# The copy of a scan's carried state into PSUM, moved from VectorE behind the scan to ScalarE ahead of its exponential

## What was changed

The carry of each pair becomes a ScalarE activation with `keep` as its scale. It is placed behind ScalarE's conv steps and ahead of the exponential (`decays`) of the same slot, and has a semaphore of its own, `k_act`, on which TensorE's chunk states of the next pair wait. The first carry, ahead of all blocks, also moves to ScalarE. The scan keeps its place on VectorE.

```diff
-        b_dve = Steps(sem("b_dve"), "carry scan", lead=2)
+        b_dve = Steps(sem("b_dve"), "scan", lead=2)
+        k_act = Steps(sem("k_act"), "carry")
...
-            def carry(j, g):
-                dve.wait_ge(b_dve.sem, b_dve.after("scan", g - 1))
-                v_.tensor_scalar(psN3[:, :, 0], SCR[:, j, :, NC], keep[:, at(g)], None, ALU.mult
-                                 ).then_inc(b_dve.sem, 1)
...
                     if has_back:
                         scan(bb, back, gb)
-                        carry((back + 1) % NP, gb + 1)
                         masked(gb)
...
-            carry(0, 0)
             run_blocks(dve, body)
...
+            def carry(j, g):
+
+                act.wait_ge(b_dve.sem, b_dve.after("scan", g - 1))
+                a_.activation(psN3[:, :, 0], SCR[:, j, :, NC], ACT.Copy, scale=keep[:, at(g)]).then_inc(k_act.sem, 1)
...
                     if has_back:
+                        carry((back + 1) % NP, gb + 1)
                         decays(gb)
...
             act.wait_ge(w_dve.sem, w_dve.after("par", 4))
+            act.wait_ge(zeroed, 2)
+            act.wait_ge(t_dve.sem, t_dve.after("low", 18))
+            carry(0, 0)
             run_blocks(act, body)
...
-                pe.wait_ge(b_dve.sem, b_dve.after("carry", g))
+                pe.wait_ge(k_act.sem, k_act.after("carry", g))
                 pe.wait_ge(b_act.sem, b_act.after("btk", g))
```

## The program it belongs to

```python
xBC = sum((conv_w[:, k] * xp[:, k:k + L, :] for k in range(DCONV))) + conv_b
...
Lmat = jnp.exp(_segsum(Ac))
...
Y_diag = jnp.einsum('bclhn,bcshn,bhcls,bcshp->bclhp', Cc, Bc, Lmat, Xc)
decay_states = jnp.exp(A_cum[..., -1:] - A_cum)
states = jnp.einsum('bclhn,bhcl,bclhp->bchpn', Bc, decay_states, Xc)
...
def step(S, inp):
    s_c, d_c = inp
    prev = S
    S = S * d_c[..., None, None] + s_c
    return (S, prev)
...
Y_off = jnp.einsum('bclhn,bchpn,bhcl->bclhp', Cc, prevs, jnp.exp(A_cum))
y = (Y_diag + Y_off).reshape(b, L, NV, HEADDIM)
```

## Where the time went without the edit

| of the kernel before | value |
|---|---|
| time, median of 3 | 2019.55 us |
| time of the profiled execution | 2019.89 us |
| its span, first to last instruction | 2018.1 us |
| busy: TensorE, VectorE, ScalarE, GpSimd | 84%, 77%, 66%, 55% |
| mean granted TensorE clock | 0.967 |
| carry on VectorE (L521), 256 times, each | 0.25 us |
| scan on VectorE (L516), 256 times, each | 0.45 us |
| idle of VectorE ahead of MM, waiting for LM | 65.4 us in 163 waits |
| idle of VectorE ahead of the scan, waiting for the chunk states | 151.6 us in 136 waits |

### Profiler output for the unedited kernel

One profiled execution on the slowest core, in us unless ns is written; L12 is line 12 of the kernel. 1 busy time (PEld: TensorE's weight loads), 2 busy tenths in 40 slices (PEclk: granted clock), 3 DMA queues, 4 the chain that ended last, 5 costly groups with the idle time before them and its releaser, 6 DMA issues.

```text
span 2018.1 us, 83276 instructions
## 1 busy us (share of the span) xinstructions
PE 1695.6 (84%) x36194; PEld 1341.8 (66%) x36194; DVE 1552.2 (77%) x2854; ACT 1340.3 (66%) x2382; POOL 1112.4 (55%) x998
## 2 busy tenths in 40 slices
PE   2398898989889898989989898898989898898973
PEld 1276776767777676767767676777767677776751
DVE  4477778778787877879787887878787797878673
ACT  3566777677776767776676767667676767766540
POOL 1134475655657465665747566565746556574632
PEclk9599999999999999999999999999999999999985
DMA  4100110202021120202112020202102020211102
GB/s 95 55 26 20 45 46 22 81 16 81 23 74 29 31 71 16 81 21 76 26 46 58 21 76 21 77 24 73 29 23 79 16 81 23 65 27 42 49 15 63
DMA packets 174053, 92.99 MB, mean 46 GB/s; under 512 B 78585, under 2 KB 169466, under 8 KB 173690
## 3 DMA queue, kind: packets, MB, share of 16 engines
q1 hardware_dynamic: 173690, 87.66, 15.6%
HBM read 51.43 MB, written 36.18 MB: 43 GB/s over the span
## 4 chain that ended last, share of the span: by engine, by line
DVE 37%; PE 26%; ACT 17%; POOL 9%; issue 9%; SPq 2%; DMA 1%; DVEq 0%; ACTq 0%; POOLq 0%
PE ps L1335 12%; DVE TAP L508 7%; DVE BC L505 7%; DVE MM L527 5%; POOL BC L867 5%; ACT TAP L1053 4%; ACT BC L1045 4%; PE ps L1318 3%; ACT LM L1063 2%; PE ps L1389 2%; PE ps L1455 2%; DVE SCR L516 2%; PE ps L1405 2%; DVE QM L622 1%; PE ps L1472 1%
## 5 line engine op out<-in xcount | busy, mean ns | idle before, releaser
L867 POOL TENSOR_TENSOR BC<-BC,TAP 128x512 f32<-128x512 f32 x512 | 682.9, 1334 | 705.9 <-DVE TAP L508 702.8
L1335 PE MATMUL ps<-UT,WALL 128*128 128x260 f16 x6912 | 870.6, 276 | 88.2 <-DVE TAP L508 86.1
L1335 PEld LDWEIGHTS ps<-UT,WALL 128*128 128x128 f16 x6912 | 640.1, 98 | 231.6 <-DVE TAP L508 115.6
L1045 ACT ACTIVATE BC<-ps,PAR 128x512 f32<-128x512 f32 x512 | 397.8, 777 | 443.9 <-PE ps L1335 440.9
L505 DVE SCALAR_TENSOR_TENSOR BC<-ps,PAR,BC 128x512 f32<-128x512 f32 x512 | 381.4, 745 | 105.0 <-ACT TAP L1053 101.3
L508 DVE SCALAR_TENSOR_TENSOR TAP<-ps,PAR,TAP 128x512 f32<-128x512 f32 x544 | 403.5, 742 | 0.0
L1053 ACT ACTIVATE TAP<-ps,PAR 128x512 f32<-128x512 f32 x544 | 369.3, 679 | 0.2 <-POOL BC L867 0.2
L516 DVE TENSOR_TENSOR_SCAN SCR<-D,ps 128x144 f32<-128x144 f32 x256 | 115.1, 450 | 152.9 <-PE ps L1367 151.6
L527 DVE TENSOR_TENSOR MM<-ps,LM 128x512 f32<-128x512 f32 x256 | 176.1, 688 | 65.6 <-ACT LM L1063 65.4
L1389 PE MATMUL ps<-BC 64*64 64x64 f32 x8192 | 178.4, 224 | 49.3 <-POOL BC L867 37.3
L1389 PEld LDWEIGHTS ps<-BC 64*64 64x64 f32 x8192 | 143.8, 134 | 110.2 <-POOL BC L867 94.1
(11 more groups left out here) (143 smaller groups left out, 1931.6 us busy)
## 6 DMA issues: line engine op xcount, KB each, us to landing
yo_d<-YSB SPq DMA_DIRECT2D x256, 64.0 KB
LNU<-in_L_attn_u SPq DMA_DIRECT2D x16, 512.0 KB, 6.4
yd_d<-YSB SPq DMA_DIRECT2D x256, 32.0 KB
EU<-ecs_d SPq DMA_DIRECT2D x32, 256.0 KB
YDO<-yo_d SPq DMA_DIRECT2D x128, 64.0 KB
YDO<-yd_d SPq DMA_DIRECT2D x32, 256.0 KB
EU<-in_L_attn_u SPq DMA_DIRECT2D x16, 512.0 KB, 5.5
out<-XRB SPq DMA_DIRECT2D x32, 256.0 KB, 2.3
```

What stands on the lines that cost most here:

```text
L867: g_.tensor_tensor(dst, dst, TAP[tile][:, :], ALU.add).then_inc(f_pool.sem, 1)
L1045: a_.activation(halves(dst), tap(src, 3), ACT.Identity, bias=par[:, 4:5], scale=par[:, 3:4]).then_inc(f_act.sem, 1)
L1335: i = mm(dst, w[:, k, wp, :], utp[:, k, up, cols], start=n == 0, stop=n == KT * len(PARTS) - 1, skip_group_check=quadrant)
```

## On the chip

Slower: a run takes 5.5% more time than it did.

The changed kernel took 2130.12 us (2129.03 to 2136.91, 4 runs) beside 2020.66 us of the kernel before in the same session. The ratio is 1.0548, 95% interval 1.0521 to 1.0575: slower by about 111 us. The profiled execution spans 2127.2 us; the mean granted TensorE clock is 0.966 and was 0.967, so the clock doesn't explain it.

What follows compares the result with a forecast made beforehand. No engine was held saturated; the order of small steps sets the pace. A mean delay of about 0.55 us over 146 pairs gives 80 us, slack and added pairs set against each other: 2100 us, between 2058 and 2145.

Steps and rivals of the forecast that it cites:

- scan and exponential, which overlapped before, become a chain: On ScalarE the carry, which needs the scan, must run ahead of the exponential that writes LM, so the overlap ends.
- The handover and the copy's price: From scan end to MM: 0.09 us handover, 0.27 us or a little less for the carry, 0.60 LM, 0.09 handover.
- The delay by pair: MM later by 0.57 us in an ordinary slot, 0.85 where VectorE is busy, about 0.25 where ScalarE comes late; mean 0.55.
- The number of pairs that count: MM's 5% of the chain, some 100 us at 0.69 us each, puts about 146 of 256 pairs on the path.
- VectorE does not gain its 0.25 us: The 0.25 us copy removed between scan and MM saves VectorE nothing, since MM needs LM, which now comes later.
- The rival, that waits behind MM absorb the lateness and 24 us are won: VectorE's waits behind MM absorb the lateness; 0.25 us saved in about 95 pairs, 24 us off, 1995 us; faster: 4%.

## Review

### Why the prediction was right, and what it mis-sized

**The main cause.** The carry (the moved copy) needs the scan's result, and ScalarE works in program order. Put ahead of the exponential, it makes the exponential, and with it the decays LM and VectorE's multiplication into MM, wait: the exponential for a scan that it doesn't need, and MM for the late LM. The changed kernel took 1.0548 of its time before, 111 us more. With the carry left on VectorE and only this wait added to the exponential it was 1.0459, 93 us more, of which up to 14 us may be a lower granted clock in three of its four runs. With the same wait one instruction later, behind the exponential, it was 1.0017. With the carry on ScalarE but behind the exponential it was 0.9974: the loss is the place of the copy and not the engine.

**That scan and exponential, which overlapped before, become a chain, with VectorE idle between: right.** VectorE idled 65.4 us ahead of MM in the kernel before and 255.5 us in the changed one, in every pair, 0.94 us in most. The stretches from the scan's start to MM's grew by 126 us in sum; those from MM to the next pair's scan shrank by 16.

**The handover and the copy's price: a little too high.** It was reckoned that MM starts 1.05 us after the scan's end (0.09 for the handover, 0.27 for the copy, 0.60 for LM, 0.09). In an ordinary slot of the changed kernel it is 0.95 us: the scan ends at 1027.96 and the carry starts 0.04 us later; the carry takes 0.29 us, more than the 0.27 us taken over from an eviction of 128x128, but the exponential starts 0.23 us after the carry's start; it takes 0.58 us, and MM follows 0.10 us after its end. The Trainium skill, "ScalarE: Activation LUTs", section "What ACT_TABLE_LOAD costs", gives 186 ns plus 0.833 ns a column plus about 93 ns for an operand read from a pointer; by that a copy of 16 columns with its scale in a column would take an estimated 292 ns, and the trace has 293. The copy of the same size from SBUF to SBUF took 318 ns, more than that estimate. The same section of the Trainium skill says that activations back to back overlap by about 93 ns; here carry and exponential overlap by 0.06 us, and the measured numbers are the ones to go by.

**The delay by pair: nearly right.** A mean of 0.55 us was forecast, 0.57 in an ordinary slot and 0.85 in one where VectorE is busy. The mean over all pairs was 0.49 us. It was 0.75 us in the 90 pairs whose MM had followed the scan within 0.7 us (VectorE busy), 0.41 us in the 135 with 0.7 to 1.2 us, and 0.09 us in the 31 with more, where ScalarE had come late anyway and just the carry, about 0.25 us, was forecast.

**The number of pairs that count: mis-sized.** The sum was 0.55 us times 146 pairs, from MM's 5% of the chain that ended last at 0.69 us each, which is 80 us; what pairs outside the chain would add was set off against slack elsewhere. The chain of the kernel before has MM in 164 pairs, at 0.64 us on average, and that of the changed kernel in 165. Read pair by pair, from the starts in both timelines, MM came later by 86 us in sum in those 164 pairs, and the stretches from their scan to the next pair's scan grew by 86 us too. In the 92 other pairs MM came later by 40 us in sum, and these stretches grew by 24 us. So nothing was taken off by slack in the pairs of the chain, which were more than 146, and the pairs outside it added 24 us. That their delay counts in part, though the chain that ended last doesn't pass through their MM, is what the sums show; by which waits it is passed on was not followed. The slightly high delay hid some of this: 146 pairs at the measured 0.49 us would have given only 72 us. The other two kernels with a later MM agree: with the scan's wait alone MM was late by 96 us in sum and the time rose by 93 (by 79 in the one run whose granted clock was that of the kernel before); with an extra ScalarE copy ahead of each exponential it was 25 and 17.

**That VectorE does not gain its 0.25 us: right, and the prize was small.** VectorE's busy time fell by 47 us, while its idle time ahead of MM rose by 190 us. With the carry left out altogether the kernel was only 0.74% faster, 15 us.

**The rival, that waits behind MM absorb the lateness and 24 us are won: false.** 111 of the 126 us of delay came through, 88%. Its 24 us were reckoned from about 95 pairs with the scan on the chain; the scan's 2% at 0.45 us give about 90, and the trace has 79.

### What to carry to other kernels

Before work is moved to an engine with more idle time, look at what it would have to wait for, and then at what stands behind it in that engine's queue: everything there inherits the wait. A copy that nobody needs for a few microseconds belongs behind the urgent instruction, at a place where its input has long been ready; here that turned a loss of 5.5% into a gain of 0.3%. To price a delay that comes in every turn of such a cycle over engines, take the sum over all turns as the upper bound (here 88% of it came) and not only those that the chain of before passed: the turns outside it passed on 24 of their 40 us.

### What the runs showed of the hardware

A ScalarE copy of 128x16 from SBUF into PSUM, with its scale in a column, took 0.29 us (0.30 us where it stood behind the exponential), more than the eviction of 128x128 into WDT with its 0.27 us, and more than VectorE's 0.25 us for the same copy. Placed directly ahead of another activation it cost less than its record shows: the exponential started 0.23 us after the carry's start, and the exponential's own record was 578 ns where it was 597 ns (medians). A copy of the same size with source and destination both in SBUF took 318 ns (median); the exponential began 0.21 to 0.22 us after its start where nothing else held it.
